# A head's transposes of P: all on TensorE, or seven of eight items on the DMA crossbar

**Trace summary.** One profiled execution on the slowest core, in us unless ns is written; L12 is line 12 of the kernel. 1 busy time (PEld: TensorE's weight loads), 2 busy tenths in 40 slices (PEclk: granted clock), 3 DMA queues, 4 the chain that ended last, 5 costly groups with the idle time before them and its releaser, 6 DMA issues.

```text
span 1939.7 us, 29400 instructions; the slowest of 8 cores (1936.6 to 1939.7 us)
## 1 busy us (share of the span) xinstructions
PE 1823.3 (94%) x10896; PEld 945.0 (49%) x10896; DVE 862.9 (44%) x1727; ACT 740.0 (38%) x1014; POOL 52.0 (3%) x102
## 2 busy tenths in 40 slices
PE   3689998999999999999998999999999999999999
PEld 2545554555555555555554444444444444444444
DVE  3532225777777777777776222212221222122210
ACT  3653445788888878878776000000000000000000
POOL 0000000000000000000000000000000000000000
PEclk9899999999999999999999999999999999999999
DMA  9766642212122221212122956655665566556620
GB/s 239 239 166 139 135 75 42 37 29 39 29 39 31 36 36 32 40 28 42 26 44 50 169 115 133 117 105 111 133 117 107 109 133 121 106 108 131 123 74 22
DMA packets 30523, 174.95 MB, mean 90 GB/s; under 512 B 3504, under 2 KB 7600, under 8 KB 15792
## 3 DMA queue, kind: packets, MB, share of 16 engines
q0 software_dynamic: 14112, 102.80, 33.4%
q1 hardware_dynamic: 16272, 70.26, 10.8%
HBM read 259.06 MB, written 16.78 MB: 142 GB/s over the span
## 4 chain that ended last, share of the span: by engine, by line
PE 86%; issue 4%; ACT 4%; DVE 3%; DMA 3%; DVEq 0%; ACTq 0%; POOLq 0%; SPq 0%
PE psE L692 23%; PE psE L658 23%; PE psQ L550 17%; PE psV L653 6%; PE psT L635 6%; PE psS L621 5%; PE psV L550 3%; PE psKV L588 2%; DMA xblk<-x 2%; ACT pt L526 1%; DVE sb L400 1%; ACT xnt L499 1%; ACT xn_tm L479 1%; DMA wqs<-wq 1%; DVE qat L383 1%
## 5 line engine op out<-in xcount | busy, mean ns | idle before, releaser
L658 PE MATMUL psE<-xnt,wit 128*128 128x512 bf16 x2048 | 449.5, 379 | 0.5 <-DVE wit L426 0.5
L692 PE MATMUL psE<-qat,wot 128*128 128x512 bf16 x2048 | 447.1, 379 | 0.0
L550 PE MATMUL psQ<-xnt,wqs 128*128 128x512 bf16 x1728 | 415.3, 380 | 13.8 <-DVE qat L383 11.9
L515 ACT ACTIVATE pb<-sb,mx 128x2048 bf16<-128x2048 f32 (+7 forms) x256 | 323.4, 1263 | 35.2 <-DVE mx L400 34.2
L526 ACT COPY pt<-psT 128x1024 bf16<-128x1024 bf16 (+5 forms) x384 | 293.4, 801 | 113.0 <-PE psT L635 112.4
L692 PEld LDWEIGHTS psE<-qat,wot 128*128 128x128 bf16 x2048 | 200.7, 98 | 241.3
L658 PEld LDWEIGHTS psE<-xnt,wit 128*128 128x128 bf16 x2048 | 199.4, 98 | 239.1 <-issue 0.7
L400 DVE CUSTOM_DVE_ANT_0 sb<-psS,rel_s 128x1024 f32<-128x1024 f32 (+3 forms) x256 | 261.4, 1021 | 96.2 <-PE psS L621 69.2
L453 DVE SCALAR_TENSOR_TENSOR wit<-wit,sct 128x4096 bf16<-128x4096 bf16 x31 | 137.2, 4425 | 335.3 <-DMA wit<-wqi 335.3
L550 PEld LDWEIGHTS psQ<-xnt,wqs 128*128 128x128 bf16 x1728 | 158.4, 98 | 162.9 <-issue 18.7
L635 PE MATMUL psT<-ident_s,pb 128*128 128x128 bf16 x2304 | 175.9, 219 | 27.2 <-ACT pt L526 26.5
(11 more groups left out here) (44 smaller groups left out, 606.9 us busy)
## 6 DMA issues: line engine op xcount, KB each, us to landing
xblk<-x SPq DMA_DIRECT2D x16, 2048.0 KB, 10.2
wqs<-wq POOLq DMA_DIRECT2D x32, 1024.0 KB, 10.3
wit<-wqi POOLq DMA_DIRECT2D x32, 1024.0 KB, 11.6
wot<-wo POOLq DMA_DIRECT2D x32, 1024.0 KB, 18.8
xo<-xT SPq DMA_DIRECT2D x32, 512.0 KB, 18.5
out<-xo SPq DMA_DIRECT2D x32, 512.0 KB, 14.5
wkvb<-wkv POOLq DMA_DIRECT2D x1, 2048.0 KB, 32.0
sct<-scales SPq DMA_DIRECT2D x32, 64.0 KB, 16.8
```

The lines of the kernel that those rows point to most:

```text
L515: e.activation(p_slice(g, n), s_slice(g, 0, n), AF.Exp, bias=mx[:, g % 4 * 2 + k:g % 4 * 2 + k + 1], scale=-1.0, accum_out=sm[:, g % 4:g % ...
L550: ins = e.matmul(q_bank(i)[:], wqs[:, w0:w0 + 128], xnt[:, dt * 1024 + qc * 512:dt * 1024 + (qc + 1) * 512], start=(dt == 0), stop=(dt == 31))
L658: return e.matmul(e_bank(ob, half), wit[ob % 3][:, dt * 128:(dt + 1) * 128], xnt[:, dt * 1024 + half * 512:dt * 1024 + (half + 1) * 512], ...
L692: ins = e.matmul(e_bank(ob, half), wot[ob % 4][:, h * 128:(h + 1) * 128], qat[:, h * 1024 + half * 512:h * 1024 + (half + 1) * 512], start ...
```

**Timings so far.**

| | before |
|---|---|
| median of three runs | 1944.22 us |
| profiled execution, its own time | 1941.27 us |
| its span, slowest core (core 7) | 1939.7 us |
| spans of the cores | 1936.6 to 1939.7 us |
| granted TensorE clock, mean of a core | 0.992 to 0.996 |
| busy: TensorE, VectorE, ScalarE | 1823.3, 862.9, 740.0 us |
| chain that ended last, by engine | TensorE 86%, issue 4%, ScalarE 4%, VectorE 3%, DMA 3% |

**Computes.**

```python
x = hidden_states                                  # 4 x 2048 x 4096
xn = layernorm(x)
q = (xn @ Wq).reshape(B, S, 32, 128)               # 32 heads of 128
k, v = split(xn @ Wkv)                             # one K and one V for all heads
scores = einsum("bqhd,bkd->bhqk", q, k) * 128 ** -0.5 + slopes * rel
scores = where(causal, scores, -inf)
attn = einsum("bhqk,bkd->bqhd", softmax(scores), v)
W = ((w_q - 128).reshape(O, I // 32, 32) * scales).reshape(O, I)
return x + attn.reshape(B, S, 4096) @ Wo + xn @ W.T
```

**Change tried.** Of a head's eight items, only j = 7 (16 blocks) is still transposed by TensorE and copied by ScalarE. The other seven (56 blocks) are transposed from `pb` to `pt` by one DMA each, issued in the order of the items on SyncE's queue, each after its normalising and after the product with V of the head before that read the same places. `pb` has eight places, one for each item of a head, where it had four; the space comes from a smaller DMA scratch area. The products with V wait for the DMAs of their items. Transposes and products with V come five items behind the scores, not four. The copies of Q (heads 10 and later) and of the products with V move from VectorE to ScalarE.

```diff
-LAG = 4
+LAG = 5
...
-def groups_of(j):
-
-    n = 2 * j + 2
-    return [(0, n)] if n <= 8 else [(0, n // 2), (n // 2, n)]
-
-
-CH0, GR0 = [0], [0]
+def on_pe(j):
+
+    return j == 7
+
+
+CH0 = [0]
...
-    GR0.append(GR0[-1] + len(groups_of(_j)))
-NCH, NGR = CH0[NI], GR0[NI]
+NCH = CH0[NI]
+P_OFF = [256 * sum(_j + 1 for _j in ORDER[:_i]) for _i in range(8)]
+NGR = 2 * NH
+
+
+def group_count(g):
+
+    return 2 * (g // 8 + (1 if g % 8 > ORDER.index(7) else 0))
...
-BASE = 16512
+SCRATCH = 8192
+BASE = SCRATCH + 128
...
-O_PT = O_PB + 12288
+O_PT = O_PB + 18432
...
-    nc = bass.Bass("TRN2", target_bir_lowering=False)
+    nc = bass.Bass("TRN2", target_bir_lowering=False, dynamic_dma_scratch_size=SCRATCH)
...
-    pb = at("pb", [128, 2 * 2048 + 2 * 1024], BF16, offset=O_PB)
+    pb = at("pb", [128, 36 * 256], BF16, offset=O_PB)
...
-        qv_ok = sem("qv_ok")
...
+        px_ld = [sem(f"px_ld{i}") for i in range(8)]
...
 
         def p_slice(g, n):
 
-            p0 = g // 2 % 2 * 2048 if g % 2 == 0 else 4096 + g // 2 % 2 * 1024
+            p0 = P_OFF[g % 8]
             return pb[:, p0:p0 + n]
+
+        def pt_blocks(j):
+
+            n = 2 * j + 2
+            if j >= 4:
+                return bass.AP(pt, (j - 4) * 128, [[18 * 512, 128], [512, n], [1, 128]])
+            return bass.AP(pt, 17 * 512 + (3 - j) * 128, [[18 * 512, 128], [-512, n], [1, 128]])
 
         def s_slice(g, a, b):
             s0 = 0 if g % 2 == 0 else 2048
...
                             in_=scales_d[:, ob * 128:(ob + 1) * 128]).then_inc(sc_ld[ob], 16)
             e.wait_ge(tr_ok, 4 * 15)
             e.dma_start(out=rel[:], in_=rel_d).then_inc(rel_ld, 16)
+            for g, (h, j) in enumerate(ITEMS):
+                if on_pe(j):
+                    continue
+                e.wait_ge(pn_ok, g + 1)
+                if h >= 1:
+                    e.wait_ge(av_ok, 2 * h - 1 if j >= 4 else 2 * h)
+                e.dma_start_transpose(out=pt_blocks(j), in_=p_slice(g, 256 * (j + 1))).then_inc(px_ld[g % 8], 16)
             for ob in range(NOB + 1):
                 if ob < NOB:
                     if ob >= 3:
...
+                        for i in range(8):
+                            if not on_pe(ORDER[i]):
+                                e.wait_ge(px_ld[i], 16 * NH)
...
-            def q_evict(i):
-                h, qc = QG[i]
-                e.wait_ge(q_ok, i + 1)
-                e.tensor_scalar(qat[:, h * 1024 + qc * 512:h * 1024 + (qc + 1) * 512], psQ[:],
-                                ATT_SCALE / SLOPES[h], None, ALU.mult).then_inc(qv_ok, 1)
-
...
-                for i in range(NQ1, len(QG)):
-                    if q_upto(g - 2) < (i - NQ1 + 1) * 32 <= q_upto(g - 1):
-                        q_evict(i)
...
                 n = 256 * (j + 1)
                 k = len(chunks_of(j)) - 1
                 e.wait_ge(mx_ok, CH0[g + 1])
-                if g >= 4:
-                    e.wait_ge(pt_ok, GR0[g - 3])
-                e.activation(p_slice(g, n), s_slice(g, 0, n), AF.Exp, bias=mx[:, g % 4 * 2 + k:g % 4 * 2 + k + 1],
-                             scale=-1.0, accum_out=sm[:, g % 4:g % 4 + 1]).then_inc(ex_ok, 1)
+                if g >= 8:
+                    if on_pe(j):
+                        e.wait_ge(pt_ok, group_count(g))
+                    else:
+                        e.wait_ge(px_ld[g % 8], 16 * (g // 8))
+                e.activation(p_slice(g, n), s_slice(g, 0, n), AF.Exp, bias=mx[:, g % 8 * 2 + k:g % 8 * 2 + k + 1],
+                             scale=-1.0, accum_out=sm[:, g % 8:g % 8 + 1]).then_inc(ex_ok, 1)
 
             def pt_evict(g, k):
                 h, j = ITEMS[g]
-                i = GR0[g] + k
-                a, b = groups_of(j)[k]
+                i = group_count(g) + k
                 e.wait_ge(pt_ok, i + 1)
-                if k == 0 and g % 8 < 2 and h >= 1:
-                    e.wait_ge(av_ok, 2 * (h - 1) + 1 + g % 8)
-                c0 = a * 512 + (j - 4) * 128 if j >= 4 else (18 - b) * 512 + (3 - j) * 128
-                e.copy(bass.AP(pt, c0, [[18 * 512, 128], [512, b - a], [1, 128]]),
-                       psT[:, i % 2 * 1024:i % 2 * 1024 + (b - a) * 128].rearrange("p (i c) -> p i c", c=128)
+                if k == 0 and h >= 1:
+                    e.wait_ge(av_ok, 2 * h - 1)
+                e.copy(bass.AP(pt, k * 8 * 512 + (j - 4) * 128, [[18 * 512, 128], [512, 8], [1, 128]]),
+                       psT[:, i % 2 * 1024:(i % 2 + 1) * 1024].rearrange("p (i c) -> p i c", c=128)
                        ).then_inc(pe_ok, 1)
 
-            for g in range(NI + LAG):
-                if g >= LAG:
-                    for k in range(len(groups_of(ITEMS[g - LAG][1]))):
-                        pt_evict(g - LAG, k)
+            def av_evict(i):
+                h, lo = i // 2, i % 2
+                q0 = h * 1024 + (0 if lo else 512)
+                e.wait_ge(av_ok, i + 1)
+                e.copy(qat[:, q0:q0 + 512], psV[:]).then_inc(ao_ok, 1)
+
+            for g in range(NSTEP):
+                for i in range(NQ1, len(QG)):
+                    if q_upto(g - 2) < (i - NQ1 + 1) * 32 <= q_upto(g - 1):
+                        q_evict(*QG[i])
+                if LAG <= g < NI + LAG and on_pe(ITEMS[g - LAG][1]):
+                    pt_evict(g - LAG, 0)
+                    pt_evict(g - LAG, 1)
                 if g < NI:
                     exps(g)
+                if g >= 8 and g % 8 == LAG - 1:
+                    av_evict(2 * (g // 8 - 1))
+                if g >= 8 and g % 8 == LAG:
+                    av_evict(2 * (g // 8 - 1) + 1)
 
         def tensor_program(e):
             def q_matmul(i, dt):
...
                     if NQ1 > i >= 2:
                         e.wait_ge(qa_ok, i - 1)
                     if i >= NQ1:
-                        e.wait_ge(qa_ok, NQ1)
-                    if i > NQ1:
-                        e.wait_ge(qv_ok, i - NQ1)
+                        e.wait_ge(qa_ok, i)
                 w0 = h % 2 * D + dt * 128
                 ins = e.matmul(q_bank(i)[:], wqs[:, w0:w0 + 128],
                                xnt[:, dt * 1024 + qc * 512:dt * 1024 + (qc + 1) * 512],
...
                     ins.then_inc(sc_ok, 1)
 
             def p_transposes(g):
-                h, j = ITEMS[g]
-                n = 256 * (j + 1)
+                n = 256 * (ITEMS[g][1] + 1)
                 e.wait_ge(pn_ok, g + 1)
-                for k, (a, b) in enumerate(groups_of(j)):
-                    gid = GR0[g] + k
+                for k in range(2):
+                    gid = group_count(g) + k
+                    e.wait_ge(xe_ok, 4 * NT)
                     if gid >= 2:
                         e.wait_ge(pe_ok, gid - 1)
-                    for i in range(b - a):
-                        kb = a + i if j >= 4 else b - 1 - i
+                    for i in range(8):
+                        kb = k * 8 + i
                         ins = e.transpose(psT[:, gid % 2 * 1024 + i * 128:gid % 2 * 1024 + (i + 1) * 128],
                                           p_slice(g, n)[:, kb * 128:(kb + 1) * 128], ident[:])
                     ins.then_inc(pt_ok, 1)
...
             def by_v(i):
 
                 h, lo = i // 2, i % 2
-                e.wait_ge(pe_ok, GR0[8 * h + 7 + lo])
+                for k in range(8):
+                    if ORDER[k] >= 4 and not lo or ORDER[k] < 4 and lo:
+                        if on_pe(ORDER[k]):
+                            e.wait_ge(pe_ok, 2 * (h + 1))
+                        else:
+                            e.wait_ge(px_ld[k], 16 * (h + 1))
                 if i >= 1:
                     e.wait_ge(ao_ok, i)
                 nkb = 8 if lo else 16
...
                     by_v(2 * (g // 8 - 1))
                 if g >= 8 and g % 8 == LAG:
                     by_v(2 * (g // 8 - 1) + 1)
-                if LAG <= g < NI + LAG:
+                if LAG <= g < NI + LAG and on_pe(ITEMS[g - LAG][1]):
                     p_transposes(g - LAG)
                 for m in range(q_upto(g - 1) if g else 0, q_upto(g)):
                     q_matmul(NQ1 + m // 32, m % 32)
                 for m in range(f_upto(g - 1), f_upto(g)):
                     if m == 0:
                         e.wait_ge(d0_ok, 4)
-                        e.wait_ge(qv_ok, len(QG) - NQ1)
+                        e.wait_ge(qa_ok, len(QG))
                     if m == 32:
                         e.wait_ge(mx_ok, NCH)
                     ins = f_matmul(0, m % 32, m // 32, m % 32 == 0, False)
```

More of the change, by code:

```diff
@@ L191, in build_nc @@
     lnmv = at("lnmv", [128, 2 * 4], F32, offset=O_SM + 2208)
-    mx = at("mx", [128, 4 * 2], F32, offset=O_SM + 2240)
-    sm = at("sm", [128, 4], F32, offset=O_SM + 2272)
-    rc = at("rc", [128, 4], F32, offset=O_SM + 2304)
+    mx = at("mx", [128, 8 * 2], F32, offset=O_SM + 2240)
+    sm = at("sm", [128, 8], F32, offset=O_SM + 2304)
+    rc = at("rc", [128, 8], F32, offset=O_SM + 2336)
     with ExitStack() as stk:
@@ L398, in row_min @@
```

(12 more changed lines are left out.)

**After the run.** New time over old: 1.0466, so slower.

The changed kernel takes 2034.82 us (median; 2032.49 to 2291.11) beside 1943.63 us for the kernel before, a ratio of 1.0466 with a 95% interval of 1.0442 to 1.049: slower by 91 us.

A forecast was written before the change was run, and what follows sets the result against it. TensorE was taken to bound the attention heads, with the transposing DMAs' pace unknown. From 1944 us, 1944 - 117 - 19 + 35 + 15 = 1858 us, 8 times in 10 between 1815 and 2080 us.

The forecast's parts named there:

- the queue of the DMAs: Transposing DMAs' 256-byte rows move at about 60% pace, 30 us a head; kernel takes 2155 us; slower by over 2%: 0.31.
- -19 for the waits for their copies: Attention: TensorE's waits for ScalarE's copies of transposes, 16.5 us in the window, shrink by at most 19 us over all heads.
- TensorE sets the pace: Attention's 32 heads: TensorE busy 483.85 of 510 us, ScalarE 409.91, VectorE 395.42; the chain lies 86% on TensorE.
- Removed transposes are worth 117 us: Attention: taking 56 of 72 transposes a head off TensorE saves 78 us in the 500 us window, 117 us for 32 heads.
- The 0.85 taken off for overlap: TensorE's four matmul groups sum to 562 us in 500, so 0.85 of the transposes' 117.7 us counts: 100 us.
- About 44 waits of 0.8 us for Q's copies cost 35 us: Attention: Q has one bank; its copy stands behind a 1.26 us exponential on ScalarE, with fewer matmuls to hide it: 35 us.
- Neither ScalarE nor VectorE becomes the limit: Attention: ScalarE loses 320 of 384 copies (195.8 us in the window), takes 44 of Q and 64 of the product with V.
- The longer lag at the end costs some 15 us: At the end, the longer lag of transposes and products with V adds some 15 us.

**Why the prediction was wrong.**

The main cause of the 91 us: taking 56 of 72 transposes of a head off TensorE removed about 85 us of its work, but TensorE then waited 166.8 us in the attention stage, 46.4 before, and ran part of it at the lower clock, which gave 39 us back; another 14 us came at the end. The prediction said 1858 us, 1815 to 2080; the kernel took 2034.82. That the range holds the result is in the main luck: the forecast was of a faster kernel, and the one way to end slower that it named, the queue of the DMAs, is one cost of three.

The prediction's sum was -117 us for the transposes, -19 for the waits for their copies, +35 for waits for Q's copies and +15 at the end. In the same terms the traces show -85, -26, +77 (all waits before Q's matmuls) and +14, and three terms that the sum did not have: +37 for the scores' waits, +33 for the waits of the products with V, most of it for the DMAs, and +39 for the clock; the last 2 us lie ahead of the first scores. The steps one by one:

- "TensorE sets the pace", 94 to 95% busy: true of the kernel before, and it misled. The transposes were also what TensorE did while copies and row minima were on their way. With them gone, three hand-offs hold it up, one of which the change itself made worse (the copies of Q on ScalarE) and one of which it made (the DMAs). Each of three edits alone takes off some 30 us: Q's copies back on VectorE 2004.42 us (ratio 1.0466 to 1.0321), Q's weight loads from head 12 on cut to a thirty-second 2001.01 us (1.0303), four places for the scores in place of two 2005.96 us (1.0337). All three together come to 1937.8 us (0.9976). The parts sum to 4.4% of the time before, together they give 4.9%: these three account for the loss, and no one of them does alone. Only the first undoes a part of the change. The other two take away limits that the kernel before had as well, and were not tried on it; its scores waited 5.5 us in the stage, and none of its products waited for a DMA.
- "Removed transposes are worth 117 us": mis-sized. Busy time times clock in the stage fell from 697 to 612 us in the changed kernel, and to 614 to 623 us in the runs built on it: 74 to 85 us. The 0.85 taken off for overlap was not enough. The likely reason, not shown, is that the busy time of 76 ns a transpose counts an end that the next matmul covers.
- "About 44 waits of 0.8 us for Q's copies cost 35 us": the mechanism was right and its size was not. Measured were 33 waits of 2.4 us, 80.5 us, 11.9 before: a copy waits for the whole exponential in front of it and for the row minimum in front of that. The move to ScalarE costs time without any transposing DMA: with the copies of Q and of the products with V on ScalarE and all transposes on TensorE the kernel took 2013.39 us, 71 us more than before, with 48.7 us of waits for Q's copies. Moving work to the engine that would have the most idle time left put it behind waits. VectorE's order gives the copy earlier: 40.3 us of waits in the changed kernel with Q's copies put back there. That is still 28 us more than the 11.9 of the kernel before on the same engine; that part came with the rest of the change.
- "Neither ScalarE nor VectorE becomes the limit": true of their busy times (446.69 and 511.51 of 817.90 us), but their latency did. The scores' wait for row minima, 5.4 us before and 39.4 after, wasn't in the sum. Large items share one place for their scores, so the row minimum of item 6 waits for the exponential of item 7 to end, and so on down to item 4.
- "The queue needs 30 us a head and TensorE waits before each product with V" was the way named for a slower end. Its price a head was wrong and its cause half right. Left alone the transposes are quick: one of 14 blocks (issued at 786.8 us), 448 KB, landed in 4.1 us, and a head's seven keep SyncE about 10 us in their issue (7 * 1.42 us, the median). But a weight load of Q beside them, 1024 KB, holds them up: one of 10 blocks then took 13.91 us to land. That cost 26.4 us of direct waits in 8 of the stage's products, 4.7 with the loads cut. In 9 us beside a load the queue of the transposes moved 1642 packets of 0.25 KB and the load 144 of 7.3 KB, and the transposes 5024 in 9 us without it. The Trainium skill, "DMA: Bandwidth & Descriptors", section "Queues, rings and completion order", says that a DMA engine takes turns between queues by whole packets. No run here shows the turns: the counts, 11 to 1, are not those of one profile packet each in turn.
- The clock was in no term. It was granted in full in the stage before (1.00) and at 0.94 after. Where TensorE had stood still for 7.49 us, waiting for transposes, the same 16 matmuls of a product with V took 5.52 us in place of 2.97. The windows of four stretches, with the granted clock third from the end: a product of 2.97 us, that wait, the slow product, and the work behind it:

```profile
780.00:783.00 3.00, 3.00 (x18) 1.55 (x19) 1.85 (x6) 1.76 (x3) 0.00 (x0) 1.00 0.00 0
800.00:809.30 9.30, 1.98 (x9) 0.71 (x8) 4.15 (x11) 4.25 (x6) 0.00 (x0) 0.74 1.05 142
809.50:815.00 5.50, 5.48 (x17) 2.31 (x18) 0.00 (x0) 0.00 (x0) 0.00 (x0) 0.53 0.01 2
815.00:818.00 3.00, 3.00 (x22) 1.69 (x20) 0.92 (x3) 0.59 (x1) 0.00 (x0) 1.00 0.00 0
```

  It fell to 1.2 GHz while the engine stood still, and was at 2.4 GHz again behind the product. This wait was paid a second time in this way. Added up over the stage in windows of 1 us, 79 us of TensorE's busy time lay at the lower clock; half of that is about the 39 us above.
- "The longer lag at the end costs some 15 us": 14 us, from 890.5 to 904.7 us behind the last scores. The number came out, but by luck: what the trace shows there is not the price of a fifth item but one wait of 14.24 us for a transposing DMA, which took 16.29 us to land beside the first weight loads of the last stage. In the kernel with all transposes on TensorE and lag 4, but the copies on ScalarE, the end takes 891.0 us (2011.0 - 1120.0).

What stays open: with all three edits the kernel is still only level with the one before. Its attention stage is 28 us shorter (715.20 us against 743.20): TensorE is busy 70 us less in it and idle 42 us more. At the end, where it has the same big loads, it loses 15 us in one wait of 15.2 us for a transposing DMA. What idle time is left in the stage stands before the one bank of Q (40.5 us), before the scores (32.5 us) and before the products with V (15.2 us). A second bank for Q was not tried, nor were the longer lag and the eight places for P by themselves. The copies of the products with V stayed on ScalarE in that run, and TensorE waited 3.9 us for them.

**What to carry to other kernels.**

When an engine at 95% of its time is relieved of work, the next thing to look at is what that work covered: take the slack of each hand-off beside it (a single bank, the number of places, the place of a copy in another engine's order) and put it into the sum before the saved time. A short copy that frees a bank belongs on the engine whose order reaches it first, not on the one with the lowest busy share. Small DMAs that an engine waits for need a look at which large loads run beside them.

**What the runs showed of the hardware that was not expected.**

- The crossbar transpose itself is fast: in a stretch without a load 1.25 MB in 9 us with pauses, and 448 KB in 4.1 us from issue to landing, 0.29 us for each of its 14 blocks. The Trainium skill, "VectorE: DVE Perf Modes", section "The three transpose paths", gives 1309 ns for a block of 128x128 on that path; the trace differs: a DMA of many blocks shows far less for each, and none of one block alone was run.
- A transposing DMA beside a load holds up the issuing engine as well: SyncE took 6.80 us over one issue behind the load of 765.07 us, and 10.99 us at most, in an issue begun 1.3 us ahead of the load of 658.54 us, where the median is 1.42 us. More than 12 us away from any load, up to 1050 us, the longest issue took 2.45 us.
